# Cross attention: where the rope key split, the query split and the weight maxima stand at a change of rows

## Chip, cores and metric

One core of one Trainium2 chip runs the whole program. The metric is device time in microseconds. The engines are TensorE (PE), VectorE (DVE), ScalarE (ACT), GpSimd (POOL) and SyncE (SP), which issues the transfers; each works through its own instructions in the order in which the program lists them, and they meet at semaphores.

## What is computed

A layer of a Perceiver in float32 on x (4 x 128 x 1024) and a context (4 x 2048 x 256): cross attention with latent queries and rope keys, then self attention, then a feed-forward block whose matmuls emulate 8-bit floats with one scale per tensor. Cut to the two parts that the change touches:

```python
    # cross attention, 4 rows b, 16 heads h
    kv_rope = kv_c * cos[None] + _rotate_half(kv_c) * sin[None]
    q_r = jnp.einsum('bshq,hqr->bhsr', q_big, W_qr)
    k_r = jnp.einsum('bld,hdr->bhlr', kv_rope, W_kr)
    scores = jnp.einsum('bhsr,bhlr->bhsl', q_r, k_r)
    attn = jax.nn.softmax(scores, axis=-1)
    ctx_c = jnp.einsum('bhsl,bld->bhsd', attn, kv_rope)
    ctx_lat = jnp.einsum('bhsd,hkd->bshk', ctx_c, w_kc_kv)
    ...
    # feed-forward: the scale of each weight needs its largest absolute value
    scale_w = jnp.maximum(jnp.max(jnp.abs(w)) / FP8_MAX, 1e-06)
    w8 = (w / scale_w).astype(jnp.float8_e4m3fn)
```

## The kernel before

Matmuls keep float32 accuracy by splitting each operand into a high and a low half: ACT copies the high half (`_hi`), DVE subtracts it from the source to get the low half (`_lo`), and `product` (L66 to L68) sums three matmuls, high by high, high by low, low by high. So nearly every matmul of PE waits for one instruction of ACT and one of DVE ahead of it.

The cross attention runs from about 123 to 1010 us of the span. It has 32 steps g: 4 rows b of the batch, and in each row 8 pairs p of heads, two heads i = 0, 1 to a pair. `u` is the parity of p and picks one of two buffers, `v` is the other. Step g does three things side by side. For its own pair it turns the probabilities (`turn(g,i,c)`, four chunks c to a head, L640) and multiplies them with the context (`mix(g,i,c)`); for the pair before it finishes the output (`turn_out`, `latent`); and for the pair ahead, g+1, it makes the keys (`keys(g+1,v,c)`) and the scores (`scores(g+1,v,c)`, L672). On DVE the partners are `lo_chunk(g,i,c)` (tile xa_pt_lo, L1002), `keys_lo(g+1,c)` (xa_kr_lo, L981) and `scores_kept(g+1,i,c)` (xa_probs, L987); `last_scores` holds the last four of these and the two maxima (L992) on which ACT's exponentials (L858) wait. `turn(g,0,2)` waits for `lo_chunk(g,0,0)`, since there are two banks for four chunks.

`stage(g+2)` prepares the pair two steps ahead: ACT copies the high halves of its rope key map (xa_wkr) and of its queries (xa_qs), DVE subtracts (L972 for xa_wkr_lo, L975 for xa_qs_lo). PE needs xa_wkr_lo at the first `keys(g+2,.,0)`, which is in step g+1 right after `turn(g+1,0,0)` and `turn(g+1,0,1)`, and xa_qs_lo at `scores(g+2,.,0)`. DVE's `stage` is the last thing in its step; ACT's stands in the middle, after `hi_chunk(g,1,1)`.

Between these, the cross attention also prepares the feed-forward weights. In rows 0 and 1 DVE takes the largest absolute value of four weight tiles in each step (`largest(g,j)`, L1008). The tiles come in two buffers, j % 2; SP waits for `largest(g,j)` (semaphore w_seen) before it loads tile 4g+j+2 into the same buffer, and its list goes on only then: the next step's rope key map (`load_keys`, L561) stands behind the last of them. After all 64, `row_max` (L1111) takes the maximum over the tiles, PE's `spread_maxima` (L715) turns it across the partitions, and DVE's `fp8_scales` (L1032 to L1040) makes the scales, which ACT's `scale_tile` waits for in step 16. In rows 2 and 3 each step scales and rounds two tiles (`scale_tile`; `rounding(g,j,part)`, L1017, L1021, L1027).

In the last step of a row (`row_end`, g = 7, 15, 23) PE also turns the next row's context, and POOL, as soon as the last `mix` of the row lets go of the natural keys (xa_kn), splits those of the next row with four pairs of instructions (L617, L619). A step later the row after next is loaded and POOL rotates it (L243 to L252), about one step's length of work. The first step of a row is `row_start` (g = 8, 16, 24).

In the `row_end` step of rows 0 and 1 all four `largest` stand at the end of DVE's step, then the inverses, then `stage`; in the other steps of these rows two stand in the middle and two at the end, ahead of the inverses and `stage`.

Of the kernel before, what the change touches and what calls it, by code (L numbers as in the profile page):

```python
# [42 lines left out]
NW = 2 * FT  # L43
# [438 lines left out]
def cross_attention(nc, mem, rope, context, kt_hi, kt_lo, following, lat_ready, q_lat, lat, ctx_dram, wkr_dram, wkv_dram, ffn_dram, w_max, w_scale, w_inv,  # L482
# [7 lines left out]
    with ExitStack() as own:  # L490
# [62 lines left out]
        def ahead_exists(g, n):  # L553
            return type(g) is not int or g + n < NS

        with nc.Block() as block:
# [73 lines left out]
            def _(pe):  # L630
# [78 lines left out]
                def spread_maxima(g):  # L709

                    pe.wait_ge(scales, 1)
                    pe.wait_ge(scores_out, 8 * g + 8)
                    for w in range(2):
                        cols = slice(w * P, (w + 1) * P)
                        mm = pe.transpose(s_bank[1][1][:, cols], row_max[:, w:w + 1].broadcast_to([P, P]),  # L715
                                          mem.ident[:, :])
                    mm.then_inc(spread, 1)

                def step(g, b, p, u, kind):
                    v = 1 - u  # L720
                    row = b if kind in ("start", "row_start") else None
                    turn(g, 0, 0)
                    turn(g, 0, 1)
                    if kind == "row_end":
                        following_row(g, b, u)
                    elif kind == "end":
                        last(g, u)
                    else:
                        keys(g + 1, v, 0, None)
                        if kind != "start":  # L730
                            turn_out(g - 1, 1, False)
                        if kind == "row_start" and b == 2:
                            spread_maxima(g)
                        turn(g, 0, 2)
                        turn(g, 0, 3)
                        if kind != "start":
                            latent(g - 1, 1, v)
                        keys(g + 1, v, 1, None)
                        mix(g, 0, 0, row)
                        mix(g, 0, 1, row)  # L740
                        turn(g, 1, 0)
                        turn(g, 1, 1)
                        if kind == "row_start" and b == 2:
                            pe.wait_ge(scales, 2)
                        scores(g + 1, v, 0)
                        scores(g + 1, v, 1)
                        keys(g + 1, v, 2, None)
                        mix(g, 0, 2, row)
                        keys(g + 1, v, 3, None)
                        mix(g, 0, 3, row)  # L750
                        turn(g, 1, 2)
                        turn(g, 1, 3)
                        scores(g + 1, v, 2)
                        scores(g + 1, v, 3)
                        mix(g, 1, 0)
                        turn_out(g, 0, True)
                        mix(g, 1, 1)
                        latent(g, 0, u)
                        mix(g, 1, 2)
                        mix(g, 1, 3)  # L760
# [208 lines left out]
            def _(dve):  # L969
# [78 lines left out]
                def step(g, b, p, u, kind):  # L1048
                    v = 1 - u
                    more, row_end = ahead_exists(g, 1), kind == "row_end"  # L1050

                    def context_chunks(*chunks):
                        for c in chunks:
                            context.vector(dve, b + 1, c, ctx_banks)

                    lo_chunk(g, 0, 0)
                    lo_chunk(g, 0, 1)
                    if row_end:
                        context_chunks(0, 1, 2)
                        lo_chunk(g, 0, 2)  # L1060
                        context_chunks(3)
                        lo_chunk(g, 0, 3)
                        context_chunks(4)
                        keys_lo(g + 1, 0)
                        context_chunks(5, 6)
                        keys_lo(g + 1, 1)
                        context_chunks(7)
                    else:
                        if more:
                            keys_lo(g + 1, 0)  # L1070
                        lo_chunk(g, 0, 2)
                        if kind == "row_start" and b == 2:
                            fp8_scales()
                        lo_chunk(g, 0, 3)
                        if more:
                            keys_lo(g + 1, 1)
                    if b < 2 and not row_end:
                        largest(g, 0)
                        largest(g, 1)
                    elif b >= 2:  # L1080
                        rounding(g, 0, 0)
                    lo_chunk(g, 1, 0)
                    lo_chunk(g, 1, 1)
                    if more:
                        scores_kept(g + 1, 0, 0)
                        scores_kept(g + 1, 1, 0)
                        if not row_end:
                            keys_lo(g + 1, 2)
                        scores_kept(g + 1, 0, 1)
                        if row_end:  # L1090
                            keys_lo(g + 1, 2)
                        scores_kept(g + 1, 1, 1)
                    if b >= 2:
                        rounding(g, 0, 1)
                    if more:
                        keys_lo(g + 1, 3)
                    if b >= 2:
                        rounding(g, 0, 2)
                    lo_chunk(g, 1, 2)
                    lo_chunk(g, 1, 3)  # L1100
                    if more:
                        last_scores(g + 1)
                    if b < 2:
                        if row_end:
                            largest(g, 0)
                            largest(g, 1)
                        largest(g, 2)
                        largest(g, 3)
                        if row_end and b == 1:
                            dve.wait_ge(w_seen, NW)  # L1110
                            dve.tensor_reduce(row_max[:, :], w_max[:, :].rearrange("p (w t) -> p w t", w=2), AX_X,  # L1111
                                              ALU.max).then_inc(scales, 1)
                    else:
                        rounding(g, 1, 0)
                        rounding(g, 1, 1)
                    if more:
                        inverse(g + 1, 0, v)
                    if b >= 2:
                        rounding(g, 1, 2)
                    if more:  # L1120
                        inverse(g + 1, 1, v)
                    if ahead_exists(g, 2):
                        stage(g + 2, *pair_ahead(b, p, 2), u)

                dve.memset(warm[:, :], 0.0).then_inc(warm_ready, 1)
                stage(0, 0, 0, 0)
# [947 lines left out]
```

## Time and profile before

| | |
|---|---|
| median of three runs | 1659.42 us (1658.39 to 1663.47) |
| the profiled execution | 1658.38 us |
| its span, first to last instruction | 1656.6 us |
| mean granted TensorE clock | 0.979 of full |
| PE busy | 1566.7 us, 95% |
| DVE busy | 1104.4 us, 67% |
| ACT busy | 813.2 us, 49% |
| POOL busy | 370.4 us, 22% |
| DMA | 191 MB, 115 GB/s over the span |

The page shows PE as the engine with the most work; what it can't do is idle. The chain of work that ended last, as the page follows it back, stays in the feed-forward block at the end and says nothing of the cross attention, so for that one asks which instructions of PE waited, for whom and where: the view of waits, and the timeline of PE, where an idle time and the engine that ended it stand in brackets behind the instruction.

### The profile page before, as it was taken

The page shows a single profiled execution, that of the slowest core. Times are in us where ns is not written, and L with a number is a line of the kernel's source. Part 1 is how long each engine was busy: PE and PEld are TensorE (multiplying, and loading weights), DVE is VectorE, ACT ScalarE, POOL GpSimd, SP SyncE. Part 2 cuts the span into 40 slices and gives each one's busy share as a digit, 9 for nine tenths or more (in the row PEclk, how much of TensorE's full clock was granted, in tenths as well). Part 3 has the DMA queues.
Part 4 walks back from the last instruction along what each step waited for, and adds up shares of the span by engine and source line. Part 5 has one row for each costly group of instructions (what it writes and reads, how often), then busy time and mean ns, then how long its engine had stood idle before and what let it go on. Part 6 is the DMA issues. An engine that isn't in the chain of part 4 may idle for free. (4 is left out here: it accounts for less than half of the span.)

```text
span 1656.6 us, 26898 instructions
## 1 busy us (share of the span) xinstructions
PE 1566.7 (95%) x9548; PEld 1300.5 (79%) x9548; DVE 1104.4 (67%) x1864; ACT 813.2 (49%) x1378; POOL 370.4 (22%) x196
## 2 busy tenths in 40 slices
PE   7988999989999989999899998998999999997988
PEld 6976888878888877989798887887878887785433
DVE  4126777767777678787878775557656565548887
ACT  2123544544544555766576664326555555323453
POOL 0602600032300117000300003524334333440000
PEclk9998999999999999999999999999999999998999
DMA  8611423223323142222122223334445543321543
GB/s 349 211 43 56 148 87 118 90 67 137 108 87 108 52 143 65 80 80 64 61 83 80 77 87 124 114 140 153 152 152 181 191 160 120 110 74 52 170 116 120
DMA packets 65555, 191.01 MB, mean 115 GB/s; under 512 B 7232, under 2 KB 11456, under 8 KB 64704
## 3 DMA queue, kind: packets, MB, share of 16 engines
q1 hardware_dynamic: 65472, 189.89, 34.5%
q8 instruction: 54, 0.88, 0.2%
q14 instruction: 29, 0.24, 0.0%
HBM read 170.98 MB, written 18.87 MB: 115 GB/s over the span
## 5 line engine op out<-in xcount | busy, mean ns | idle before, releaser
L66 PE MATMUL bank<-xa_kn,xa_pt_hi 128*128 128x256 f32 x1024 | 299.5, 292 | 0.2 <-ACT xa_mixed L864 0.2
L68 PE MATMUL bank<-xa_kn,xa_pt_lo 128*128 128x256 f32 x1024 | 289.7, 283 | 0.0
L67 PE MATMUL bank<-xa_kn,xa_pt_hi 128*128 128x256 f32 x1024 | 289.5, 283 | 0.0
L66 PEld LDWEIGHTS bank<-xa_kn,xa_pt_hi 128*128 128x128 f32 x1024 | 194.7, 190 | 15.1 <-DVE xa_pt_lo L1002 10.1
L1002 DVE TENSOR_TENSOR xa_pt_lo<-bank,xa_pt_hi 128x512 fp32r<-128x512 f32 x256 | 165.1, 685 | 53.3 <-ACT xa_pt_hi L853 51.0
L67 PEld LDWEIGHTS bank<-xa_kn,xa_pt_hi 128*128 128x128 f32 x1024 | 195.2, 191 | 3.6
L68 PEld LDWEIGHTS bank<-xa_kn,xa_pt_lo 128*128 128x128 f32 x1024 | 194.9, 190 | 0.0
L849 ACT CAST xa_kr_hi<-bank 128x512 fp32r<-128x512 f32 x128 | 75.1, 587 | 231.6 <-PE bank L68 231.6
L987 DVE TENSOR_SCALAR_CACHE_REDUCE xa_probs<-bank 128x512 f32<-128x512 f32 x256 | 165.7, 684 | 3.2 <-PE bank L672 3.2
L66 PE MATMUL bank<-xt_hi,sa_w_hi 128*128 128x512 f32 (+1 forms) x408 | 164.6, 403 | 0.9 <-DVE xt_lo L199 0.6
L853 ACT CAST xa_pt_hi<-bank 128x512 fp32r<-128x512 f32 x256 | 139.0, 594 | 53.5 <-PE bank L640 53.4
L981 DVE TENSOR_TENSOR xa_kr_lo<-bank,xa_kr_hi 128x512 fp32r<-128x512 f32 x128 | 88.5, 692 | 111.8 <-ACT xa_kr_hi L849 111.6
L68 PE MATMUL bank<-xt_hi,sa_w_lo 128*128 128x512 f32 (+1 forms) x408 | 156.1, 382 | 0.0
L67 PE MATMUL bank<-xt_lo,sa_w_hi 128*128 128x512 f32 (+1 forms) x408 | 155.9, 382 | 0.0
L1445 POOL TENSOR_TENSOR sa_w_lo<-sa_w,sa_w_hi 128x1024 fp32r<-128x1024 f32 x48 | 119.2, 2486 | 160.9 <-ACT sa_w_hi L1529 160.9
L1234 POOL TENSOR_TENSOR op_w_lo<-op_w,op_w_hi 128x1024 fp32r<-128x1024 f32 x32 | 78.4, 2456 | 314.8 <-ACT op_w_hi L1209 314.8
L66 PE MATMUL bank<-kt_hi,xa_wkr_hi 128*128 128x512 f32 x256 | 116.5, 455 | 29.3 <-DVE xa_wkr_lo L972 26.2
L640 PE MATMUL bank<-ident,xa_probs 128*128 128x128 f32 x1024 | 136.0, 276 | 6.3 <-DVE xa_pt_lo L1002 3.2
L858 ACT ACTIVATE xa_probs<-xa_probs,xa_neg_max 128x2048 f32<-128x2048 f32 x64 | 127.8, 2002 | 2.2 <-DVE xa_neg_max L992 2.2
L617 POOL CAST xa_kn<-rope_kv 128x1024 fp32r<-128x1024 f32 x16 | 17.9, 1118 | 478.2 <-PE bank L68 423.7
L640 PEld LDWEIGHTS bank<-ident,xa_probs 128*128 128x128 f32 x1024 | 117.2, 143 | 8.9 <-DVE xa_pt_lo L1002 4.8
L1250 DVE TENSOR_TENSOR op_s<-heads,op_s 128x512 fp32r<-128x512 f32 x32 | 73.4, 2304 | 71.6 <-ACT op_s L1213 71.5
(158 smaller groups left out, 3271.3 us busy)
## 6 DMA issues: line engine op xcount, KB each, us to landing
xa_w_tile<-in_ffn SPq DMA_DIRECT2D x96, 512.0 KB, 3.7
sa_w<-in_wqkv SPq DMA_DIRECT2D x48, 512.0 KB, 5.3
sa_f_raw<-in_ffn SPq DMA_DIRECT2D x32, 512.0 KB, 4.3
ml_w<-ffn SPq DMA_DIRECT2D x64, 256.0 KB, 2.7
qp_wlat<-in_wlat SPq DMA_DIRECT2D x16, 576.0 KB, 6.1
qp_wq<-in_wq SPq DMA_DIRECT2D x16, 512.0 KB, 4.6
rope_kv<-in_ctx SPq DMA_DIRECT2D x4, 2048.0 KB, 10.9
xa_wkv<-in_wkv SPq DMA_DIRECT2D x32, 256.0 KB, 2.6
```

Of the source, the lines that this page charges most:

```text
L66: pe.matmul(out, w_hi, m_hi, start=first, stop=False)
L67: pe.matmul(out, w_hi, m_lo, start=False, stop=False)
L68: return pe.matmul(out, w_lo, m_hi, start=False, stop=last)
L640: mm = pe.transpose(t_bank[c % 2][:, t * P:(t + 1) * P], probs[i][:, col:col + P], mem.ident[:, :])
L849: act.copy(kr_hi[c % 2][:, :], k_bank[:, :]).then_inc(kr_hi_ready, 1)
L853: act.copy(pt_hi[:, c * QT:(c + 1) * QT, :], t_bank[c % 2][:, :].rearrange("p (t s) -> p t s", s=S)).then_inc(pt_hi_ready, 1)
L858: act.activation(probs[i][:, :], probs[i][:, :], ACT.Exp, bias=neg_max[i][:, 0:1], scale=1.0, accum_out=total[i][:, 0:1]).then_inc(exp_don ...
L981: dve.tensor_tensor(kr_lo[c % 2][:, :], k_bank[:, :], kr_hi[c % 2][:, :].bitcast(F32), ALU.subtract).then_inc(kr_lo_ready, 1)
L987: dve.tensor_scalar(probs[i][:, c * W:(c + 1) * W], s_bank[i][c % 2][:, :], 1.0, None, ALU.mult, ALU.max, accum_out=cmax[i][:, c:c + 1]).t ...
L1002: dve.tensor_tensor(pt_lo[:, rows, :], t_bank[c % 2][:, :].rearrange("p (t s) -> p t s", s=S), pt_hi[:, rows, :].bitcast(F32), ALU.subtrac ...
L1234: pool.tensor_tensor(w_lo[u][:, :], w[u % 2][:, :], w_hi[u][:, :].bitcast(F32), ALU.subtract)\
L1445: pool.tensor_tensor(w_lo[i][:, :], w[i][:, :], w_hi[i][:, :].bitcast(F32), ALU.subtract)\
```

## The change

It moves instructions on DVE and two transposes on PE; nothing is added or taken away, and SP, ACT and POOL keep their lists.

- `stage(g+2)` on DVE goes from the end of the step to its middle, behind `scores_kept(g+1,1,1)`, in every step but the `row_end` of rows 0 and 1.
- In those two steps, g = 7 and 15, `largest(g,0)` takes that place; `stage` follows `last_scores`, and `largest(g,1)` and `largest(g,2)` come behind it.
- Their fourth, `largest(g,3)`, goes to the next step, the `row_start`, between `lo_chunk(g+1,0,3)` and `keys_lo(g+2,1)`.
- `row_max` follows it there in step 16, and `fp8_scales` moves behind `keys_lo(g+1,1)`.
- PE's `spread_maxima` moves from ahead of `turn(g,0,2)` to behind `mix(g,0,0)`.

```diff
--- before.py
+++ after.py
@@ -729,14 +729,14 @@
                         keys(g + 1, v, 0, None)
                         if kind != "start":
                             turn_out(g - 1, 1, False)
-                        if kind == "row_start" and b == 2:
-                            spread_maxima(g)
                         turn(g, 0, 2)
                         turn(g, 0, 3)
                         if kind != "start":
                             latent(g - 1, 1, v)
                         keys(g + 1, v, 1, None)
                         mix(g, 0, 0, row)
+                        if kind == "row_start" and b == 2:
+                            spread_maxima(g)
                         mix(g, 0, 1, row)
                         turn(g, 1, 0)
                         turn(g, 1, 1)
@@ -1069,11 +1069,17 @@
                         if more:
                             keys_lo(g + 1, 0)
                         lo_chunk(g, 0, 2)
+                        lo_chunk(g, 0, 3)
+                        if kind == "row_start" and b > 0 and b <= 2:
+                            largest(g - 1, 3)
+                        if kind == "row_start" and b == 2:
+                            dve.wait_ge(w_seen, NW)
+                            dve.tensor_reduce(row_max[:, :], w_max[:, :].rearrange("p (w t) -> p w t", w=2), AX_X,
+                                              ALU.max).then_inc(scales, 1)
+                        if more:
+                            keys_lo(g + 1, 1)
                         if kind == "row_start" and b == 2:
                             fp8_scales()
-                        lo_chunk(g, 0, 3)
-                        if more:
-                            keys_lo(g + 1, 1)
                     if b < 2 and not row_end:
                         largest(g, 0)
                         largest(g, 1)
@@ -1090,6 +1096,10 @@
                         if row_end:
                             keys_lo(g + 1, 2)
                         scores_kept(g + 1, 1, 1)
+                    if row_end and b < 2:
+                        largest(g, 0)
+                    elif ahead_exists(g, 2):
+                        stage(g + 2, *pair_ahead(b, p, 2), u)
                     if b >= 2:
                         rounding(g, 0, 1)
                     if more:
@@ -1100,16 +1110,13 @@
                     lo_chunk(g, 1, 3)
                     if more:
                         last_scores(g + 1)
-                    if b < 2:
-                        if row_end:
-                            largest(g, 0)
-                            largest(g, 1)
+                    if row_end and b < 2:
+                        stage(g + 2, *pair_ahead(b, p, 2), u)
+                        largest(g, 1)
+                        largest(g, 2)
+                    elif b < 2:
                         largest(g, 2)
                         largest(g, 3)
-                        if row_end and b == 1:
-                            dve.wait_ge(w_seen, NW)
-                            dve.tensor_reduce(row_max[:, :], w_max[:, :].rearrange("p (w t) -> p w t", w=2), AX_X,
-                                              ALU.max).then_inc(scales, 1)
                     else:
                         rounding(g, 1, 0)
                         rounding(g, 1, 1)
@@ -1119,8 +1126,6 @@
                         rounding(g, 1, 2)
                     if more:
                         inverse(g + 1, 1, v)
-                    if ahead_exists(g, 2):
-                        stage(g + 2, *pair_ahead(b, p, 2), u)
 
                 dve.memset(warm[:, :], 0.0).then_inc(warm_ready, 1)
                 stage(0, 0, 0, 0)
```

## Rows read from the trace of the kernel before

**Rows 1.** Waits of PE, 120 to 1000 us: us in total, times, longest.
```profile
PE bank L66 <- DVE xa_wkr_lo L972: 26.2, 6, 6.7
PE bank L640 <- DVE xa_pt_lo L1002: 3.2, 4, 0.8
```

**Rows 2.** Timeline of PE: start, us, line, tile; in brackets idle time before, releaser.
```profile
364.45 0.79 PE L66 MATMUL bank<-kt_hi,xa_wkr_hi 128*128 128x512 f32 x1 [6.67 <-DVE xa_wkr_lo L972]
...
369.31 0.48 PE L66 MATMUL bank<-kt_hi,xa_wkr_hi 128*128 128x512 f32 x1
...
585.54 0.80 PE L66 MATMUL bank<-kt_hi,xa_wkr_hi 128*128 128x512 f32 x1 [6.69 <-DVE xa_wkr_lo L972]
...
591.00 0.48 PE L66 MATMUL bank<-kt_hi,xa_wkr_hi 128*128 128x512 f32 x1
...
643.07 0.49 PE L66 MATMUL bank<-kt_hi,xa_wkr_hi 128*128 128x512 f32 x1 [3.01 <-DVE xa_wkr_lo L972]
...
645.74 1.25 PE L640 MATMUL bank<-ident,xa_probs 128*128 128x128 f32 x8 [0.81 <-DVE xa_pt_lo L1002]
...
647.20 0.47 PE L66 MATMUL bank<-kt_hi,xa_wkr_hi 128*128 128x512 f32 x1
...
809.19 0.79 PE L66 MATMUL bank<-kt_hi,xa_wkr_hi 128*128 128x512 f32 x1 [5.45 <-DVE xa_wkr_lo L972]
...
813.56 0.48 PE L66 MATMUL bank<-kt_hi,xa_wkr_hi 128*128 128x512 f32 x1
```

**Rows 3.** Stretches: length; busy PE, PEld, DVE, ACT, POOL; granted clock, DMA, GB/s.
```profile
365.00:366.00 1.00, 1.00 (x4) 0.76 (x3) 0.80 (x2) 0.00 (x0) 0.00 (x0) 0.50 0.60 177
```

**Rows 4.** Timeline of DVE at the row change 0 to 1.
```profile
354.01 2.34 DVE L1008 TENSOR_REDUCE w_max<-xa_w_tile 128x1 f32<-128x1024 f32 x2
...
362.22 2.18 DVE L972 TENSOR_TENSOR xa_wkr_lo<-xa_wkr,xa_wkr_hi 128x256 fp32r<-128x256 f32 x1
364.32 0.28 DVE L975 TENSOR_TENSOR xa_qs_lo<-q_lat,xa_qs_hi 128x128 fp32r<-128x128 f32 x1
...
374.90 1.29 DVE L1002 TENSOR_TENSOR xa_pt_lo<-bank,xa_pt_hi 128x512 fp32r<-128x512 f32 x2 [0.35 <-ACT xa_pt_hi L853]
```

**Rows 5.** Line 972 over the run: ns least, median, most; first, last start.
```profile
L972 DVE TENSOR_TENSOR xa_wkr_lo<-xa_wkr,xa_wkr_hi x32: 404/426/2482, 123.3 to 964.7; 128x256 fp32r<-128x256 f32 x32
```

**Rows 6.** Timeline of POOL at the same row change.
```profile
353.80 1.05 POOL L617 CAST xa_kn<-rope_kv 128x1024 fp32r<-128x1024 f32 x1
354.92 2.40 POOL L619 TENSOR_TENSOR xa_kn<-rope_kv,xa_kn 128x1024 fp32r<-128x1024 f32 x1
```

**Rows 7.** Timeline of POOL and DVE at the end of step 9.
```profile
418.17 2.21 POOL L248 TENSOR_TENSOR rope_kv<-rope_kv,rope_cos 128x1024 f32<-128x1024 f32 x1
418.30 2.23 DVE L975 TENSOR_TENSOR xa_qs_lo<-q_lat,xa_qs_hi 128x128 fp32r<-128x128 f32 x1
```

**Rows 8.** DMA issues of the weight tiles: count, size, median us to landing.
```profile
xa_w_tile<-in_ffn SPq DMA_DIRECT2D x96, 512.0 KB, 3.7
```

**Rows 9.** Timeline of DVE, an ordinary step of row 1.
```profile
431.86 0.69 DVE L981 TENSOR_TENSOR xa_kr_lo<-bank,xa_kr_hi 128x512 fp32r<-128x512 f32 x1 [1.12 <-ACT xa_kr_hi L849]
...
434.92 0.69 DVE L981 TENSOR_TENSOR xa_kr_lo<-bank,xa_kr_hi 128x512 fp32r<-128x512 f32 x1 [1.15 <-ACT xa_kr_hi L849]
```

**Rows 10.** Timeline of DVE at the row change 2 to 3.
```profile
806.66 2.48 DVE L972 TENSOR_TENSOR xa_wkr_lo<-xa_wkr,xa_wkr_hi 128x256 fp32r<-128x256 f32 x1
```

**Rows 11.** Timeline of all engines, an ordinary step of row 2.
```profile
659.48 0.69 DVE L981 TENSOR_TENSOR xa_kr_lo<-bank,xa_kr_hi 128x512 fp32r<-128x512 f32 x1
...
661.86 0.40 PE L672 MATMUL bank<-xa_kr_hi,xa_qs_hi 64*128 64x512 f32 x2
...
663.89 0.16 DVE L992 TENSOR_REDUCE xa_neg_max<-xa_cmax 128x1 f32<-128x4 f32 x1
...
664.87 2.01 ACT L858 ACTIVATE xa_probs<-xa_probs,xa_neg_max 128x2048 f32<-128x2048 f32 x1
```

**Rows 12.** One stretch, the rotation of row 2: columns as in rows 3.
```profile
401.00:431.00 30.00, 28.81 (x204) 24.78 (x203) 23.45 (x44) 13.82 (x27) 27.94 (x20) 1.00 0.36 112
```

## The prediction, made before the change was run

> **What bounds the kernel.** I read the page first: PE is busy 95% of a 1656.6 us span, so a gain has to come out of PE's idle time or its clock. Next I read who waited for whom on PE from 120 to 1000 us, the cross attention. One line is nearly all of it: PE stands 26.2 us, in six waits, for xa_wkr_lo, the low half of the rope key map, which `stage` makes on DVE [rows 1]. Then I read PE's timeline for the places. Three waits, 6.67, 6.69 and 5.45 us, stand at the row changes 0 to 1, 1 to 2 and 2 to 3 (steps 8, 16 and 24), a fourth of 3.01 us at step 18 [rows 2]. The other two are the start, which the change leaves alone, and 0.4 us in step 10.
>
> A long wait costs more than its length. After the 6.67 us the granted clock is 0.50, the lower of the two levels, 1.2 GHz [rows 3], and the first matmul takes 0.79 us; after the 3.01 us it takes 0.49, so there the clock had not fallen [rows 2]. I therefore measure from the start of `keys(g+2,0)` to that of `keys(g+2,1)`. Undisturbed it is 3.32 us (step 18: 647.20 - 643.07, less the 0.81 us wait inside), and the first `turn(g,0,2)` comes 1.86 us after the start (645.74 - 0.81 - 643.07) [rows 2]. So each row change costs:
> - 0 to 1: PE was free at 364.45 - 6.67 = 357.78, could have reached the second `keys` at 361.10, reached it at 369.31: 8.2 us.
> - 1 to 2: free at 578.85, could have at 582.17, did at 591.00: 8.8 us.
> - 2 to 3: free at 803.74, could have at 807.06, did at 813.56: 6.5 us.
>
> Together 23.5 us.
>
> **Why the split is late.** On DVE the step before a row change ends with all four `largest`, then the inverses, then `stage`. At 0 to 1 the first two `largest` take 2.34 us from 354.01, and yet wkr_lo begins only at 362.22: the other two wait for tiles that are loaded once the first two are done. Then wkr_lo takes 2.18 us [rows 4] where its median is 0.43 [rows 5].
>
> The stretch is POOL's: it is splitting the next row's keys with instructions of 1.05 and 2.40 us [rows 6]. At 418 the pattern is plain: POOL's instruction starts at 418.17 and ends at 420.38, DVE's qs_lo, issued at 418.30 and 0.28 us long where it is undisturbed, ends at 420.53 [rows 4, 7]. DVE stood for one whole POOL instruction, and POOL came in between the two halves of `stage`.
>
> **The change, part by part.**
>
> *Row change 0 to 1.* `largest(7,0)` moves into an idle stretch of DVE ahead of `keys_lo(g+1,3)`, and its tile's reload is issued some 7 us earlier. `stage` comes right after the last scores, at 354.01. wkr_lo stands for the CAST until 354.85 and ends at 355.15, ahead of PE's 357.78: that wait is gone. I assume qs_lo loses the next turn, as at 418, to the subtraction that ends at 357.3 or a little after: done at 357.7. PE needs qs_lo only at the scores, 8 us on. What is late next is the queue behind it: two `largest` (2.34), two inverses (0.2), then the first `lo_chunk` (0.65, half of the 1.29 for two): done at 360.9. PE's `turn(8,0,2)` waits for it and could go at 357.78 + 1.86 = 359.64: **new wait 1.3 us**, and the second `keys` starts at about 362.4.
>
> The fourth `largest` now stands in step 8 behind four lo_chunks and one keys_lo, at about 363.5, done at 364.7. The tile after next is loaded only then; SP's wait for it holds up the next rope key map too, which ACT asks for some 4 us later; it comes right behind the tile, and I count it with the tile. The tile lands after 3.7 us [rows 8], so `largest(8,1)` ends at about 369.6. Behind it is `lo_chunk(8,1,0)`, which in the old run came 5.6 us after the second `keys` (374.90 against 369.31 [rows 2, 4]), so it is wanted at 368.0: 1.6 us late. DVE's idle time ahead of `keys_lo(.,2)`, 1.12 us [rows 9], takes most; 0.5 us reaches PE at `keys(.,3)`. Gain 8.2 - 1.3 - 0.5 = 6.4 us (bounds 4 to 8.2).
>
> Whose turn it is at 355.15 decides the 1.3 us. At 418 POOL had it [rows 7], and my sum goes by that row. The Trainium skill ("SBUF — State Buffer", Who interferes with whom) has it that a DVE instruction with two SBUF inputs and a GpSimd one that reads SBUF exclude each other for a whole instruction, and that issue order decides who blocks. That speaks against a `stage` placed where POOL splits keys. The trace agrees that the loser stands for the whole instruction (418.30); by issue order DVE's second half could also win, and the sum would then be 21.9 instead of 19.3 us.
>
> *Row change 1 to 2.* The old waits are alike (6.67 and 6.69 us), the work on DVE and POOL is the same, and I take the same distances. `row_max` and `fp8_scales` add under 1.5 us on DVE behind the fourth `largest`, ahead of ACT's scale_tile, which stands ahead of `hi_chunk(1,0)`; I take 0.5 us for what gets through and 0.3 for the two transposes of `spread_maxima`, moved and not removed. Gain 8.8 - 1.3 - 0.8 = 6.7 us (5 to 8.8).
>
> *Row change 2 to 3.* `stage` moves into the middle of step 23, before POOL starts. The rounding at the end stays, slowed by POOL until 806.66, where wkr_lo began [rows 10]. Without it the first `lo_chunk` ends at 807.3; PE wants it at 803.74 + 1.86 = 805.6. Gain 6.5 - 1.7 = 4.8 us (3.5 to 6.5).
>
> *Steps under POOL's rope rotation* (1, 9, 17). At the end of steps 1 and 9 `stage` leaves, and with it a wait of 0.8 us at the first `turn(.,0,2)` of the next step (four such, 3.2 us together [rows 1], one in the last step, where nothing changes): 2 x 0.8 = 1.6 us. In the middle it costs up to 2.5 us on DVE, but the scores that need `keys_lo(.,3)` come 2.4 us after its start [rows 11]. In step 17 roundings fight POOL too, and DVE is the bound from there to step 18: what is taken from the end comes back in the middle. I take 0.3 of the 3.8 us waited there (-1 to 3).
>
> *Ordinary steps.* `stage` undisturbed is 0.6 us (0.43 and 0.28, overlapping). In rows 0 and 1 DVE idles 1.15 us ahead of `keys_lo(.,3)` [rows 9]: free. In rows 2 and 3 there is no idle time there; `keys_lo(.,3)` starts 0.6 us later, but its scores follow 2.4 us after its old start, and the maximum, done at 664.05, has 0.8 us before the exponential at 664.87 [rows 11]. Hidden with 0.2 us to spare. If that cover is gone, each of some 12 such steps pays up to 0.6: 7.3 us. I take 0.5 in all.
>
> Sum: 6.4 + 6.7 + 4.8 + 1.6 + 0.3 - 0.5 = 19.3 us. The profiled execution took 1658.38 us (its span and 1.8 around it), 1.0 under the median of 1659.42 and at the low end of the runs; off the median it gives **1640.1 us**.
>
> **Rivals.**
> - *The middle of the step has no room* (0.15). Speaks for it: DVE busy without a gap there in rows 2 and 3. Against: the slack of 0.8 us. 12 x 0.6 = 7.3 us lost: 1647.
> - *The wait changes its name* (0.08): behind `stage` at the row change stand two `largest`, and if POOL takes two more turns (3.4 us) or tiles land late, PE stands as long at `turn(.,0,2)`. 2 x 3.4 us: 1647. Against: one turn each at 418.
> - *DVE keeps its turn* (0.10). qs_lo follows wkr_lo at once and the 1.3 us vanish at two changes: 1637.5. For it: the two ask within 0.3 us of each other at 354.92 [rows 6]. Against: 418. Here the rule of the Trainium skill cited above leaves it open.
> - *Slower* (0.04). DVE's moved `stage` is starved for all of a rotation, since POOL always asks again at once. From 401 to 431 POOL is busy for 27.9 us [rows 12]; `stage` would ask in the middle of the step, some 5 us into it, and stand for about 23, in steps 1, 9 and 17, of which some 2.4 us are slack [rows 11]: +62 - 19, 1702 us. It decides from a hold of about 9 us each time; the turn at 418 was one instruction.
>
> **Chances.** The forecast has 0.63, the rivals 0.15, 0.08, 0.10 and 0.04. The range reaches to 1633.5 (no new wait at any change) and to 1648.5 (no room, and one late tile). Differences within 0.3% (5 us) can't be told from no change. Slower by more: 0.04, starvation. Within: 0.05, where the first two rivals come together. Faster by more: 0.91.
>
> **What would show it.** Right: no wait of PE for xa_wkr_lo beyond the start and 0.5 us; at each change a wait of 1 to 2 us for xa_pt_lo at `turn(.,0,2)`; granted clock 1.00 throughout; wkr_lo done some 2.6 us ahead of PE's need at the changes 0 to 1 and 1 to 2. Wrong: new waits of PE for xa_kr_lo or for turned outputs in rows 2 and 3 (no room), waits over 3 us for xa_pt_lo at a change, the lower clock there still, or wkr_lo instructions over 3 us in the middle of a step.

## The result, and the profile after

The changed kernel takes 1642.28 us, median of four runs (1638.65 to 1642.45), against 1661.45 for the kernel before in the runs beside it: ratio 0.988, interval 0.9855 to 0.9905. In later runs it took 1640.8 us (1639.7 to 1645.83) against 1661.82: ratio 0.9875, interval 0.9859 to 0.9891.

Waits of PE in the profile after, from 120 to 1000 us (the view of [rows 1]: us in total, times, longest), and line 972 over the whole run (the view of [rows 5]):

```profile
PE bank L640 <- DVE xa_pt_lo L1002: 7.0, 5, 2.1
PE bank L66 <- DVE xa_wkr_lo L972: 4.1, 1, 4.1
```

```profile
L972 DVE TENSOR_TENSOR xa_wkr_lo<-xa_wkr,xa_wkr_hi x32: 416/421/1316, 127.8 to 939.0; 128x256 fp32r<-128x256 f32 x32
```

PE waits once for the low half of the key map, at the start. The five waits that were removed came to 22.1 us. What has grown is the wait for xa_pt_lo. PE's timeline after shows where: the three row changes, and between the second and the third of them steps 17 and 18 (the view of [rows 2]: start, us, line, tile, in brackets the idle time before):

```profile
360.89 0.48 PE L66 MATMUL bank<-kt_hi,xa_wkr_hi 128*128 128x512 f32 x1
...
363.92 1.25 PE L640 MATMUL bank<-ident,xa_probs 128*128 128x128 f32 x8 [1.18 <-DVE xa_pt_lo L1002]
...
365.37 0.48 PE L66 MATMUL bank<-kt_hi,xa_wkr_hi 128*128 128x512 f32 x1
...
573.24 0.48 PE L66 MATMUL bank<-kt_hi,xa_wkr_hi 128*128 128x512 f32 x1
...
576.26 1.25 PE L640 MATMUL bank<-ident,xa_probs 128*128 128x128 f32 x8 [1.17 <-DVE xa_pt_lo L1002]
...
577.72 0.47 PE L66 MATMUL bank<-kt_hi,xa_wkr_hi 128*128 128x512 f32 x1
...
620.37 0.50 PE L672 MATMUL bank<-xa_kr_hi,xa_qs_hi 64*128 64x512 f32 x2 [1.54 <-DVE xa_kr_lo L981]
624.57 0.44 PE L695 MATMUL bank<-ident,xa_mixed 128*128 128x128 f32 x2 [1.62 <-DVE xa_probs L987]
634.05 1.25 PE L640 MATMUL bank<-ident,xa_probs 128*128 128x128 f32 x8 [1.81 <-DVE xa_pt_lo L1002]
...
791.80 0.47 PE L66 MATMUL bank<-kt_hi,xa_wkr_hi 128*128 128x512 f32 x1
...
795.70 1.66 PE L640 MATMUL bank<-ident,xa_probs 128*128 128x128 f32 x8 [2.06 <-DVE xa_pt_lo L1002]
...
797.86 0.77 PE L66 MATMUL bank<-kt_hi,xa_wkr_hi 128*128 128x512 f32 x1
```

The second `keys` comes 4.48 us after the first at 0 to 1 (365.37 - 360.89), and 577.72 - 573.24 = 4.48 at 1 to 2: 1.16 more than the undisturbed 3.32. At 2 to 3 it comes 6.06 us after (797.86 - 791.80): the wait is 0.9 us longer there, and behind it the granted clock fell to 0.50, the lower level. Two stretches after that change (columns as in [rows 3]; the clock is the third figure from the end):

```profile
797.00:798.00 1.00, 1.00 (x7) 1.00 (x5) 0.69 (x1) 0.59 (x1) 1.00 (x2) 0.50 0.16 53
...
800.00:801.00 1.00, 1.00 (x9) 0.96 (x8) 0.00 (x0) 0.58 (x2) 0.63 (x1) 1.00 0.23 86
```

DVE's and POOL's timelines at 0 to 1 (the views of [rows 4, 6]):

```profile
357.37 1.10 DVE L972 TENSOR_TENSOR xa_wkr_lo<-xa_wkr,xa_wkr_hi 128x256 fp32r<-128x256 f32 x1
358.40 2.49 DVE L975 TENSOR_TENSOR xa_qs_lo<-q_lat,xa_qs_hi 128x128 fp32r<-128x128 f32 x1
360.81 2.33 DVE L1008 TENSOR_REDUCE w_max<-xa_w_tile 128x1 f32<-128x1024 f32 x2
363.06 0.21 DVE L997 RECIPROCAL xa_inv<-xa_total 128x1 f32<-128x1 f32 x2
363.19 1.26 DVE L1002 TENSOR_TENSOR xa_pt_lo<-bank,xa_pt_hi 128x512 fp32r<-128x512 f32 x2
...
371.18 1.22 DVE L1008 TENSOR_REDUCE w_max<-xa_w_tile 128x1 f32<-128x1024 f32 x1 [1.70 <-DMA xa_w_tile<-in_ffn]
372.32 1.28 DVE L1002 TENSOR_TENSOR xa_pt_lo<-bank,xa_pt_hi 128x512 fp32r<-128x512 f32 x2
```

```profile
357.16 1.04 POOL L617 CAST xa_kn<-rope_kv 128x1024 fp32r<-128x1024 f32 x1
358.27 2.46 POOL L619 TENSOR_TENSOR xa_kn<-rope_kv,xa_kn 128x1024 fp32r<-128x1024 f32 x1
360.67 1.11 POOL L617 CAST xa_kn<-rope_kv 128x1024 fp32r<-128x1024 f32 x1
```

wkr_lo stands for the CAST and is done at 358.47, 2.4 us ahead of PE's `keys`. qs_lo is issued 0.13 us behind POOL's subtraction (358.40 against 358.27), takes 2.49 us, and the two `largest`, the inverses and the first `lo_chunk` queue behind it. That is the wait of 1.18 us. The reductions beside POOL's next CAST are not slowed: 2.33 us for two, where one takes 1.22 with POOL idle (371.18). The Trainium skill ("SBUF — State Buffer", Who interferes with whom) has it that tensor_reduce never contends with GpSimd on trn2; this row agrees.

**Where the time went, row by row.** The stretches below, in us, are cut where PE's wait for xa_turned_out at L705 ends, one in each row's end; row 0 starts at the first turn of step 0, row 3 ends at the `turn` of the last step for which PE waited 0.75 us, and the last column goes on from the first turn to the first matmul of the output projection. Row 1 holds the change 0 to 1, row 2 the change 1 to 2 and steps 17 and 18, row 3 the change 2 to 3.

| kernel | row 0 | row 1 | row 2 | row 3 | first turn to output matmul |
|---|---|---|---|---|---|
| before | 187.22 | 221.07 | 224.60 | 216.62 | 871.60 |
| after | 186.05 | 212.33 | 218.26 | 213.49 | 852.21 |
| after, again | 185.98 | 212.52 | 218.30 | 213.47 | 852.35 |
| stage alone | 186.45 | 216.16 | 221.87 | 211.89 | 858.45 |
| maxima alone | 186.70 | 214.57 | 217.89 | 216.70 | 857.94 |
| short subtraction | 186.04 | 211.72 | 217.58 | 210.13 | 847.55 |
| more in the middle | 186.40 | 212.38 | 218.25 | 215.38 | 854.49 |
| `stage` late in 17 and 19 | 185.96 | 212.48 | 217.04 | 211.84 | 849.40 |
| row end in the middle | 185.98 | 211.80 | 213.63 | 211.86 | 845.35 |
| rounding later | 185.96 | 212.56 | 214.40 | 210.19 | 845.19 |
| both | 186.08 | 211.52 | 217.71 | 210.19 | 847.58 |
| both, and 17 early | 186.02 | 211.61 | 214.35 | 210.15 | 844.21 |

The cross attention gained 871.60 - 852.21 = 19.39 us. The two profiled executions differ by 15.93 (1658.38 - 1642.45): the first turn began at 143.09 in the one and at 147.62 in the other, ahead of anything that the change touches. The eleven profiles of kernels with a change all begin it between 146.47 and 147.94, and of the kernel before there is one profile only, so it is not shown whether the early start belongs to that run or to that kernel. The medians, which hold the start, differ by 19.2. From here on kernels are compared by these stretches, and by medians where there are several runs.

### The profile page after: what moved, and what is told of

It reads as the page before. It is cut to its first block and busy times, and to the rows that moved or that the text cites. A ratio compares the mean times of both kernels' runs of the same rounds, so it can differ in the third digit from the quotient of the medians.

```text
span 1640.7 us, 26887 instructions
## 1 busy us (share of the span) xinstructions
PE 1564.0 (95%) x9537; PEld 1300.8 (79%) x9548; DVE 1102.9 (67%) x1864; ACT 814.8 (50%) x1378; POOL 369.9 (23%) x196
```

## The experiments

**Each half alone.** In the kernel before, `stage` alone to the middle of every step, all four `largest` left where they were:

```diff
                         scores_kept(g + 1, 1, 1)
+                    if ahead_exists(g, 2):
+                        stage(g + 2, *pair_ahead(b, p, 2), u)
...
-                    if ahead_exists(g, 2):
-                        stage(g + 2, *pair_ahead(b, p, 2), u)
```

> Only the first half of the change: `stage` in the middle of every step, the row ends of rows 0 and 1 included; the four `largest`, the row maxima and the scales stay where they were. I measure the cross attention from PE's first `keys` to its first matmul of the output projection: 890.9 us before, 871.5 with the whole change. Theory (what decides is DVE's queue ahead of the first lo_chunk): PE waits no more for xa_wkr_lo, but at the changes 0 to 1 and 1 to 2 it waits some 3.3 us for xa_pt_lo behind four `largest` of which two wait for their tiles, and may fall to the lower clock; 877 to 880 us. Rival (the place of `stage` is the whole gain): those waits stay near 1.2 us and the stretch is 871 to 873.

And the maxima alone, with `row_max`, `fp8_scales` and `spread_maxima` as in the change, `stage` left at the end:

```diff
+                        if kind == "row_start" and b > 0 and b <= 2:
+                            largest(g - 1, 3)
...
+                    if row_end and b < 2:
+                        largest(g, 0)
...
-                    if b < 2:
-                        if row_end:
-                            largest(g, 0)
-                            largest(g, 1)
+                    if row_end and b < 2:
+                        largest(g, 1)
+                        largest(g, 2)
+                    elif b < 2:
                         largest(g, 2)
                         largest(g, 3)
```

> Only the other half: the `largest` dealt over both sides, row maxima and scales moved, `stage` at the end of every step as before. Theory: at the changes 0 to 1 and 1 to 2 `stage` begins some 4 us earlier than before but still behind two `largest` and the inverses, under POOL's split; PE waits 3 to 4 us for xa_wkr_lo there and the change 2 to 3 and the steps under the rotation stay as they were: 881 to 884 us from the first `keys` to the output projection (890.9 before, 871.5 with the whole change). Rival (the maxima are the whole gain at these two changes): waits under 1.5 us there, about 877.

(Where an expectation speaks of first keys to output matmul, that is the table's last column and some 19.25 us more.) `stage` alone took 1648.34 us, ratio 0.9932 (0.9914 to 0.9951), and gained 13.15 us in the cross attention (877.7 us in the expectation's measure, inside the theory's range). The maxima alone took 1647.81, ratio 0.9923 (0.9905 to 0.994), and gained 13.66, where my theory had some 7 to 10: a miss, and the time that the rival gave, 877 (857.94 + 19.25 = 877.2). DVE's timeline at 0 to 1, of `stage` alone:

```profile
356.77 2.33 DVE L1008 TENSOR_REDUCE w_max<-xa_w_tile 128x1 f32<-128x1024 f32 x2
361.83 1.22 DVE L1008 TENSOR_REDUCE w_max<-xa_w_tile 128x1 f32<-128x1024 f32 x1 [2.72 <-DMA xa_w_tile<-in_ffn]
363.68 1.22 DVE L1008 TENSOR_REDUCE w_max<-xa_w_tile 128x1 f32<-128x1024 f32 x1 [0.64 <-DMA xa_w_tile<-in_ffn]
364.95 1.27 DVE L1002 TENSOR_TENSOR xa_pt_lo<-bank,xa_pt_hi 128x512 fp32r<-128x512 f32 x2
```

and of the maxima alone:

```profile
362.05 0.16 DVE L997 RECIPROCAL xa_inv<-xa_total 128x1 f32<-128x1 f32 x1 [1.60 <-ACT xa_probs L858]
362.13 0.50 DVE L972 TENSOR_TENSOR xa_wkr_lo<-xa_wkr,xa_wkr_hi 128x256 fp32r<-128x256 f32 x1
362.55 2.47 DVE L975 TENSOR_TENSOR xa_qs_lo<-q_lat,xa_qs_hi 128x128 fp32r<-128x128 f32 x1
```

With `stage` alone the two late tiles (2.72 and 0.64 us of DVE waiting on transfers) stand ahead of the first `lo_chunk`, and PE waits 3.53 us for it: the same delay under another name. At 1 to 2 the same queue shows under a third name, for there `spread_maxima` comes first and needs the row maximum. PE's timeline of `stage` alone at the two changes:

```profile
365.67 1.25 PE L640 MATMUL bank<-ident,xa_probs 128*128 128x128 f32 x8 [3.53 <-DVE xa_pt_lo L1002]
...
581.13 0.43 PE L715 MATMUL bank<-ident,xa_row_max 128*128 128x128 f32 x2 [2.83 <-DVE xa_row_max L1113]
581.85 1.71 PE L640 MATMUL bank<-ident,xa_probs 128*128 128x128 f32 x8 [0.29 <-DVE xa_pt_lo L1002]
```

Behind both the granted clock falls to 0.50 (from 368 to 370 us and from 583 to 585). With the maxima alone I had expected wkr_lo to lose a whole subtraction. It came 0.2 us ahead of the end of POOL's CAST (361.29 to 362.35), took 0.50, and PE waited 0.87 and 1.13 us. What I had missed is the 1.60 us that DVE waits for the exponential ahead of the second inverse: this, not POOL, set when wkr_lo asked.

So the halves overlap: 13.15 + 13.66 = 26.8, but both in one kernel gain 19.39. In rows 1 and 2 the maxima alone gain 6.50 and 6.71 us, `stage` alone 4.91 and 2.73. Row 3's gain is `stage` alone; maxima alone have 216.70 there, as before.

**Is the rest of the wait POOL's subtraction?** In rows 1 to 3 POOL subtracts a quarter of each key block:

```diff
+                        some = rows if b == 0 else slice(q * QT, q * QT + 1)
-                        pool.tensor_tensor(kn[:, rows, DC:2 * DC], rope.kv[:, rows, :],
+                        pool.tensor_tensor(kn[:, some, DC:2 * DC], rope.kv[:, some, :],
...
```

> The changed kernel, in which POOL subtracts only a quarter of each piece of the natural keys in rows 1 to 3 (the low half of the rest keeps the values of the row before, so that part of the computation is left out); the copies stay. Theory (what is left at the row changes is DVE standing for POOL's subtractions): qs_lo takes under 1.2 us in place of 2.5, PE's waits of 1.2 us for xa_pt_lo at 0 to 1 and 1 to 2 fall under 0.4, the one of 2.1 at 2 to 3 under 0.5 and the clock does not fall there: 865 to 868 us of cross attention against 871.5. Rival (the two `largest` and the inverses set the waits): waits of 1.2 us stay, over 870.

It took 1638.47 us in one run. The timelines of DVE and then PE at 0 to 1 (in this kernel line numbers are one higher):

```profile
357.55 0.82 DVE L976 TENSOR_TENSOR xa_qs_lo<-q_lat,xa_qs_hi 128x128 fp32r<-128x128 f32 x1
...
361.88 1.29 DVE L1003 TENSOR_TENSOR xa_pt_lo<-bank,xa_pt_hi 128x512 fp32r<-128x512 f32 x2 [0.84 <-ACT xa_pt_hi L854]
...
362.62 1.25 PE L641 MATMUL bank<-ident,xa_probs 128*128 128x128 f32 x8 [0.38 <-DVE xa_pt_lo L1003]
```

qs_lo takes 0.82 us, and the first `lo_chunk` now waits for ACT, not for DVE's queue. PE's wait is 0.38 us at each of the three changes, the clock does not fall, and the cross attention takes 847.55 us, 4.7 less. So the waits of 1.18, 1.17 and 2.06 us come from DVE standing for POOL, down to a floor of 0.38 that ACT sets.

**How much room has the middle of the step?** One more reduction of 1.2 us on DVE behind `stage` in steps 24 to 29:

```diff
                         stage(g + 2, *pair_ahead(b, p, 2), u)
+                    if b == 3 and ahead_exists(g, 2):
+                        dve.tensor_reduce(spare[:, :], rope.cos[:, 0:8, :].rearrange("p t c -> p (t c)"), AX_X, ALU.max)
```

> The changed kernel with one more DVE instruction, 1.2 us long and used by nobody, behind `stage` in the middle of the six steps 24 to 29. It measures what cover the middle of a step has left with `stage` in it. By the trace of the changed kernel the scores that the turning of the output waits for are done 0.6 us ahead of it, and the maximum 0.5 us ahead of the exponential: theory, 0.6 us comes through in each step, as a wait of PE for xa_probs, 3 to 4.5 us in all (874.5 to 876 against 871.5). Rival (no cover in rows 2 and 3, as the first rival of the prediction has it): the whole 1.2 us, 7.3 in all, 879. Rival (DVE has room): nothing, 871.5.

Two of the six steps in PE's timeline (line numbers again one higher):

```profile
840.35 0.44 PE L696 MATMUL bank<-ident,xa_mixed 128*128 128x128 f32 x2 [0.28 <-DVE xa_probs L988]
866.79 0.44 PE L696 MATMUL bank<-ident,xa_mixed 128*128 128x128 f32 x2 [0.27 <-DVE xa_probs L988]
```

A step is 26.44 us (866.79 - 840.35) where it was 25.86. So 0.58 of the added 1.2 us come through, and 0.6 are covered, behind what `stage` takes already. Six times 0.58 is 3.5 us, inside the theory's 3 to 4.5, but the stretch came to 873.7 us in the expectation's measure, under its 874.5 to 876. Row 3 grew by 1.9 us only (215.38 against 213.49), since in this kernel the clock did not fall at 2 to 3; row 3 of the next two kernels shows that this is worth 1.6. In the changed kernel nothing is lost there: PE is busy for all of 160 us.

```profile
800.00:960.00 160.00, 160.00 (x1170) 142.72 (x1170) 120.31 (x243) 106.41 (x173) 0.63 (x1) 1.00 0.24 75
```

**Is step 17 worse with `stage` in its middle?** In steps 17 and 19 alone `stage` goes back to the end:

```diff
+                    late = b == 2 and u == 1 and type(p) is not int
-                    elif ahead_exists(g, 2):
+                    elif ahead_exists(g, 2) and not late:
                         stage(g + 2, *pair_ahead(b, p, 2), u)
...
+                    if late:
+                        stage(g + 2, *pair_ahead(b, p, 2), u)
```

> The changed kernel, with `stage` back at the end of the step in steps 17 and 19, which are one loop body. Theory (in step 17, under POOL's rotation, DVE is the bound and an earlier `stage` only turns one wait of PE into three): the waits of 1.54, 1.62 and 1.81 us in steps 17 and 18 become 3.0 and 0.8 again, as before the change, and row 2 takes 217.1 us between the `latent` of its neighbours' row ends in place of 218.3. Rival (the loss in row 2 comes from ordinary steps or from the moved scales): it stays at 218.3.

It took 1639.24 us in one run. PE's timeline has the old pair of waits back, without the lower clock:

```profile
630.47 0.49 PE L66 MATMUL bank<-kt_hi,xa_wkr_hi 128*128 128x512 f32 x1 [3.02 <-DVE xa_wkr_lo L972]
```

with 0.80 us at the next `turn`. Row 2 takes 217.04, 1.2 less than 218.26: in the changed kernel the move made this step dearer. Row 3 takes 211.84, 1.6 less, with the same code there and a wait of 2.03 us at 2 to 3: in this kernel the clock did not fall behind it.

**A row end without the queue.** `stage` in the middle of steps 7 and 15 too, behind `largest(g,0)`:

```diff
-                    elif ahead_exists(g, 2):
+                    if ahead_exists(g, 2):
                         stage(g + 2, *pair_ahead(b, p, 2), u)
...
-                        stage(g + 2, *pair_ahead(b, p, 2), u)
                         largest(g, 1)
```

> The changed kernel, with `stage` in the middle of steps 7 and 15 too, right behind `largest(g,0)`, so that it is done before POOL begins to split the next row's keys. I measure from the first `turn` of step 0 to the first matmul of the output projection (871.6 us before, 852.2 with the change). DVE has 0.70 us idle there behind `largest(g,0)` and `stage` takes 0.6. Theory (POOL's hold on qs_lo sets the waits of 1.2 us): at 0 to 1 and 1 to 2 PE waits 0.4 us for xa_pt_lo, as where POOL's subtractions were cut short; 850.6 us. Rival (the middle of the step has no room for both): `keys_lo(g+1,3)` comes later, PE waits there instead, 852 or more.

One run, 1634.65 us. The waits at 0 to 1 and 1 to 2 are 0.38 us, as the theory had it, but the stretch is 845.35 us where it had 850.6. Row 1 gains 0.5; row 2 gains 4.6, and of that only 0.8 is the row change; row 3 gains 1.6, again because the clock did not fall behind a wait of 2.05 us. The rest of row 2's gain is what the next kernels are about.

**The last rounding of row 2 moved into row 3's first step**, behind `keys_lo(25,0)`:

```diff
+                        if kind == "row_start" and b == 3:
+                            rounding(g - 1, 1, 2)
...
-                    if b >= 2:
+                    if b >= 2 and not (row_end and b == 2):
                         rounding(g, 1, 2)
```

> The changed kernel, with the last rounding of step 23 (1.2 us, 1.95 under POOL's split) moved into step 24, behind keys_lo(g+1,0). From the `latent` of the row end of row 2 to the last step's first turn of the third chunk it is 213.5 us with the change, 216.6 before, and 211.9 with `stage` moved alone, where the clock did not fall after the wait of 2.05 us. Theory: the wait of 2.06 us for xa_pt_lo at 2 to 3 falls to about 0.4, with no fall of the clock, 210.2 us; the lo_chunks of step 24 have room for the rounding. Rival (it only moves the wait): PE waits 1 to 2 us in step 24 for xa_pt_lo or xa_kr_lo, 211.5 or more.

One run, 1636.2 us. PE's wait at 2 to 3 is 0.39 us, the clock stays up, and row 3 takes 210.19, 3.3 less. But row 2 took 214.40, too, with nothing changed ahead of step 23.

**Both of these, and the changed kernel once more, unedited:**

> The changed kernel with two more moves: stage in the middle of steps 7 and 15 too, and the last rounding of row 2 (24 half tiles later nothing else differs) moved from the end of step 23 into step 24. Theory (each of the three waits at a row change comes from what DVE has in front of the first lo_chunk, and the two moves are independent): PE's waits for xa_pt_lo at the changes 0 to 1, 1 to 2 and 2 to 3 are 0.4 us each; row 1 takes 211.8 us, row 2 takes 213.6 where stage in step 17 comes ahead of the POOL instruction and 217.6 where it comes behind it, row 3 takes 210.2; first turn to output matmul 843.7 or 847.7 us; run 1633 to 1637 us. Rival (a gain at one change is given back at the next, as the halves of the change did when they were put together): total above 848 us, run over 1638.

> The changed kernel once more, without an edit. Theory (row 2's time hangs on which of the two, DVE's stage or POOL's second rotation instruction in step 17, is issued first, and this differs from kernel to kernel by a few tenths of a us in when the rope keys land): if POOL's rotation starts more than about 0.8 us behind turn(17,1,0), row 2 takes 214.4 us; if less, 218.3, as in the first profile. Row 3 takes 211.9 us if the clock does not fall at the change 2 to 3 and 213.5 if it does. Run 1639 to 1643 us. Rival (row 2's difference comes from the edits in the other kernels and not from the order of issue): 218.3 at any start of the rotation.

Both moves took 1636.79 us (1633.35 to 1641.63), ratio to before 0.9851 (0.983 to 0.9872). PE waits 0.38, 0.38 and 0.39 us at the changes, rows 1 and 3 come out as expected, and row 2 is the long one, 217.71. The changed kernel came out within 0.2 us in every row, with the fall of the clock at 2 to 3 (wait 2.05). Its POOL started the rotation 0.65 us behind `turn(17,1,0)`, inside the theory's 0.8, so that run could not tell the two theories apart.

A pair that can: up to step 17 the kernels "both" and "row end in the middle" hold the same instructions. Their DVE and POOL timelines, "both" first:

```profile
612.86 1.29 POOL L252 TENSOR_TENSOR rope_kv<-rope_kv,rope_tmp 128x512 f32<-128x512 f32 x1
612.92 1.51 DVE L972 TENSOR_TENSOR xa_wkr_lo<-xa_wkr,xa_wkr_hi 128x256 fp32r<-128x256 f32 x1
614.36 1.25 DVE L975 TENSOR_TENSOR xa_qs_lo<-q_lat,xa_qs_hi 128x128 fp32r<-128x128 f32 x1
615.53 2.18 DVE L1021 SCALAR_TENSOR_TENSOR xa_scaled<-xa_lift,xa_scaled 128x1024 f32<-128x1024 f32 x1
...
618.24 2.55 DVE L1027 SCALAR_TENSOR_TENSOR xa_rounded<-xa_lift,xa_scaled 128x1024 bf16<-128x1024 f32 x1
```

```profile
612.91 1.57 POOL L252 TENSOR_TENSOR rope_kv<-rope_kv,rope_tmp 128x512 f32<-128x512 f32 x1
612.91 0.42 DVE L972 TENSOR_TENSOR xa_wkr_lo<-xa_wkr,xa_wkr_hi 128x256 fp32r<-128x256 f32 x1
613.25 1.39 DVE L975 TENSOR_TENSOR xa_qs_lo<-q_lat,xa_qs_hi 128x128 fp32r<-128x128 f32 x1
614.55 1.22 DVE L1021 SCALAR_TENSOR_TENSOR xa_scaled<-xa_lift,xa_scaled 128x1024 f32<-128x1024 f32 x1
...
616.29 1.59 DVE L1027 SCALAR_TENSOR_TENSOR xa_rounded<-xa_lift,xa_scaled 128x1024 bf16<-128x1024 f32 x1
```

DVE asks at the same time in both. POOL's instruction starts 0.06 us ahead of it in the first, wkr_lo stands for that whole instruction, and both roundings are slowed behind it; in the second POOL is the one that stands (1.57 us for 1.29), and DVE's four instructions take 4.62 us and not 7.49. Row 2 is 217.71 in the one and 213.63 in the other. Wherever `stage` stood in this place, it went the same way: POOL 0.04 to 0.26 us ahead (the changed kernel twice, `stage` alone, short subtraction, more in the middle, both), wkr_lo 1.32 to 1.53 us; POOL not ahead (equal in row end in the middle, 0.06 behind in rounding later), 0.42. Kernels with equal code here differ in when the next rope keys land, which starts POOL: 0.33 to 0.81 us behind `turn(17,1,0)` in the first group, 0.85 and 0.88 in the second.

**To decide it by an edit:** both, with `stage` one instruction earlier in steps 17 and 19:

```diff
+                    early = b == 2 and u == 1 and type(p) is not int
...
+                        if early:
+                            stage(g + 2, *pair_ahead(b, p, 2), u)
                         scores_kept(g + 1, 1, 1)
...
-                    if ahead_exists(g, 2):
+                    if ahead_exists(g, 2) and not early:
                         stage(g + 2, *pair_ahead(b, p, 2), u)
```

> The kernel of the two moves, and in steps 17 and 19 DVE's stage one instruction earlier, ahead of scores_kept(g+1,1,1), so that it asks 0.6 us sooner. In the kernel of the two moves it asked at 612.92, 0.06 us behind the start of POOL's second subtraction (612.86), and stood 1.51 us. Theory (which of the two is issued first decides row 2's time): the low half of the key map is issued some 0.5 us ahead of POOL's instruction and takes 0.42 us, PE's waits in steps 17 and 18 fall from 1.75, 1.62 and 1.81 us to about 0.6 and 0.7, row 2 takes 213.6 to 214.2 us, first turn to output matmul 843.5 to 844.2; run 1631 to 1634 us. Rival (the row's time comes from the rotation itself, wherever stage stands in it): the stall moves to the next DVE instruction with two SBUF inputs, row 2 stays at 217 to 218 us, run as without this move.

It took 1633.81 us (1633.2 to 1635.39) against 1661.52: ratio 0.9839 (0.9824 to 0.9854), the fastest of all. DVE, POOL and PE in step 17:

```profile
612.37 0.86 DVE L972 TENSOR_TENSOR xa_wkr_lo<-xa_wkr,xa_wkr_hi 128x256 fp32r<-128x256 f32 x1
...
612.91 1.48 POOL L252 TENSOR_TENSOR rope_kv<-rope_kv,rope_tmp 128x512 f32<-128x512 f32 x1
...
617.44 0.49 PE L672 MATMUL bank<-xa_kr_hi,xa_qs_hi 64*128 64x512 f32 x2 [0.68 <-DVE xa_kr_lo L981]
```

wkr_lo asks 0.54 us ahead of POOL's instruction. It took 0.86, not the 0.42 expected, since it still stood for the end of POOL's instruction before. PE's other two waits are 0.64 and 0.60 us, and row 2 takes 214.35, 0.15 over the theory's range, where the rival had 217 to 218. The theory holds: who is issued first in step 17 is worth some 3.4 to 4 us here. The Trainium skill ("SBUF — State Buffer", Who interferes with whom) says that issue order decides who blocks; these rows agree, and give the size.

## Why the prediction was right, and where it was wrong

The median, 1642.28, is 2.2 us over the forecast of 1640.1; 2.0 of that is the base, for the kernel before had a median of 1659.42 at the forecast and 1661.45 in the runs beside the result. The mechanism at the row changes was right. That the gain in the cross attention, 19.39 us, falls on the sum of 19.3 is luck: the rows missed by up to 1.5 us, and the misses cancel. By rows, with the -0.5 for ordinary steps shared between rows 2 and 3:

| | forecast | measured |
|---|---|---|
| row 0 | 0.8 | 1.17 |
| row 1 | 6.4 + 0.8 = 7.2 | 8.74 |
| row 2 | 6.7 + 0.3 - 0.25 = 6.75 | 6.34 |
| row 3 | 4.8 - 0.25 = 4.55 | 3.13 |

- **Row changes 0 to 1 and 1 to 2: right in mechanism.** wkr_lo was done 2.4 us ahead at both (forecast 2.6). qs_lo lost its turn as at 418. The new waits for xa_pt_lo were 1.18 and 1.17 us (forecast 1.3). The gain to the second `keys` was 11.53 - 4.48 = 7.05 and 12.15 - 4.48 = 7.67 us (forecast 8.2 - 1.3 and 8.8 - 1.3; 11.53 and 12.15 are the same distances before, from where PE was free to the second `keys`).
- **The 0.5 us at `keys(.,3)`, and the 0.8 at 1 to 2: too dear.** `largest(8,1)` ended late as forecast and `lo_chunk(8,1,0)` began only at 372.32, yet PE's timeline has no wait at `keys(.,3)` in the profile after, and one of 0.32 us in the second profile. At 1 to 2 the wait there is 0.19 us (588.08), and the two transposes add 0.19 to their step (5.50 us from the second `keys` to the next scores, against 5.31 at 0 to 1): 0.4 in all. Row 1 gave 1.5 us more than forecast: 0.5 of it is this, and 0.37 is the wait in step 10, which the forecast set aside and which is gone as well.
- **"Granted clock 1.00 throughout": wrong, at 2 to 3.** The wait there was 2.06 us (I took 1.7), and behind it the clock was at 0.50. Row 3 takes 213.49, and 213.47 in the second profile, where three kernels with waits of 2.03 to 2.05 and no fall (`stage` alone, `stage` late in 17 and 19, row end in the middle) have 211.84 to 211.89: 1.6 us, which the term of 4.8 left out. The lower clock at a change was one of the prediction's signs of being wrong.
- **Step 17, "I take 0.3 (-1 to 3)": wrong in sign, and just outside its bounds.** PE's waits in steps 17 and 18 grew from 3.82 us (3.01 and 0.81) to 4.97 (1.54, 1.62 and 1.81), a loss of 1.15; `stage` late in 17 and 19 gives 1.2 back. The first of them is for xa_kr_lo, which stood among the signs of no room in the middle; the ordinary steps have no such wait. The step said that what is taken from the end comes back in the middle. How much comes back hangs on a turn that POOL wins by 0.25 us (615.04 against 614.79); had DVE had it, as in two other kernels, row 2 would have gained some 4 us more.
- **Ordinary steps, -0.5: hidden, with more room.** I found 0.2 us to spare behind `stage`; the added reduction shows 0.6.
- **Rivals.** No room in the middle: fell (PE busy 160.00 of 160). DVE keeps its turn: fell at both changes (358.40 behind 358.27, 570.75 behind 570.63). Starvation: fell, the longest wkr_lo is 1.32 us. The wait that changes its name is what `stage` alone does (3.53 us); dealing the maxima is what prevents it.

The misses of row 2 and row 3 (-0.4 and -1.4 us) and those of rows 0 and 1 (+0.4 and +1.5) cancel, to 0.1.

## What to carry to other kernels

When an instruction leaves the end of a queue, what stands between its old place and the next engine's first need is the new wait: list that queue, with the transfers that it waits for, ahead of trusting the gain. Two edits that shorten one queue are substitutes, so each alone tells little of the pair. Where two engines share a resource by whole instructions, look at the distance of their starts: if it is a few tenths of a us, moving one instruction decides the turn on purpose, where otherwise an unrelated transfer does.

## What was not expected of the hardware

- Starts 0.06 us apart decided which of DVE and POOL stood, and with it some 4 us of row 2.
- The clock does not follow the length of PE's wait alone. At the change 2 to 3 it fell to 0.50 behind waits of 2.06 and 2.05 us (the changed kernel, twice), and stayed at 1.00 behind 2.03 to 2.05 in four other kernels (`stage` alone, more in the middle, `stage` late in 17 and 19, row end in the middle), of which the last two have the same code at this change. It fell behind 2.83 us, with 0.29 more right after (`stage` alone, 1 to 2), and stayed up behind 3.01 (before, step 18) and 3.02 (`stage` late). What decides was not tried.
- It can fall while PE is at work again: behind the wait of 3.53 us in `stage` alone the first turn still took 1.25 us, and the matmul that started 1.5 us after the wait (367.13) was the first slow one, 0.68 us.
- The same code does not take the same time in every run: from the first output matmul to the end of the span the two profiles of the changed kernel take 640.9 and 644.2 us. That is as much as several of the effects studied here, and the reason to compare kernels by stretches of the part that was changed.
